# Queries of two heads in one block of 32 rows, split by multiplied copies

**Profiler page.** How to read it: one execution, slowest core, us unless ns; L and a number is a source line. 1 busy time by engine, 2 the same in 40 slices (tenths; PEclk the granted TensorE clock), 3 DMA queues, 4 the chain that set the end, 5 groups by cost and what they waited for, 6 DMA issues and landing times.

```text
span 523.9 us, 11803 instructions
## 1 busy us (share of the span) xinstructions
PE 506.7 (97%) x4221; PEld 488.5 (93%) x4221; DVE 317.3 (61%) x730; ACT 274.1 (52%) x441; POOL 257.3 (49%) x236
## 2 busy tenths in 40 slices
PE   9999999999999999999999999897899999999997
PEld 7899999999999999999999999786798899999997
DVE  3667777777777777777785455757346865122222
ACT  1566766667676767676764457653345652011111
POOL 2554747474747475757523368744412300145444
PEclk9999999999999999999999999999999999999999
DMA  6400000000000000000005300000500000500001
GB/s 153 123 2 1 1 2 0 0 0 0 0 0 0 0 0 0 0 0 0 0 1 230 133 2 2 0 1 20 207 1 4 3 0 4 242 0 1 0 1 45
DMA packets 6495, 15.45 MB, mean 29 GB/s; under 512 B 1424, under 2 KB 5311, under 8 KB 5696
## 3 DMA queue, kind: packets, MB, share of 16 engines
q1 hardware_dynamic: 6464, 15.03, 8.3%
HBM read 13.82 MB, written 1.20 MB: 29 GB/s over the span
## 4 chain that ended last, share of the span: by engine, by line
PE 84%; ACT 7%; DVE 4%; issue 4%; POOL 0%; ACTq 0%; DVEq 0%; POOLq 0%
PE ps L679 28%; PE ps L1022 7%; PE ps L730 6%; PE ps L687 5%; PE ps L689 5%; PE ps L688 5%; PE ps L661 4%; ACT early L1086 3%; PE ps L999 2%; PE ps L1000 2%; PE ps L1003 2%; PE ps L1002 2%; PE ps L1001 2%; PE ps L653 2%; PE ps L891 2%
## 5 line engine op out<-in xcount | busy, mean ns | idle before, releaser
L1255 POOL TENSOR_TENSOR rstd<-var,neg_half 128x4 f32<-128x4 f32 (+3 forms) x107 | 109.6, 1025 | 143.3 <-DVE var L1399 143.3
L1070 ACT ACTIVATE sq<-ps 128x512 f32<-128x512 f32 (+3 forms) x107 | 60.2, 562 | 113.2 <-PE ps L689 81.2
L679 PE MATMUL ps<-shared,x 128*128 128x128 f32 (+1 forms) x696 | 104.5, 298 | 0.4 <-ACT x L1077 0.4
L679 PEld LDWEIGHTS ps<-shared,x 128*128 128x128 f32 x696 | 93.6, 191 | 4.0 <-ACT x L1077 0.7
L679 PE MATMUL ps<-shared,early 128*128 128x128 f32 x672 | 89.7, 276 | 1.8 <-ACT early L1077 1.6
L1399 DVE TENSOR_REDUCE var<-sq 128x4 f32<-128x516 f32 (+3 forms) x107 | 68.3, 639 | 36.2 <-ACT sq L1070 35.8
L679 PEld LDWEIGHTS ps<-shared,early 128*128 128x128 f32 x672 | 82.9, 191 | 2.8 <-ACT early L1077 2.2
L1249 POOL TENSOR_TENSOR rstd<-vare,neg_half 128x10 f32<-128x10 f32 x40 | 80.3, 2008 | 7.5 <-DVE vare L1372 6.3
L1077 ACT ACTIVATE x<-ps,col 128x512 f32<-128x512 f32 (+3 forms) x96 | 71.4, 743 | 4.9 <-PE ps L730 4.8
L1406 DVE TENSOR_TENSOR yn<-ps,rstd 128x512 f32<-128x512 f32 (+3 forms) x107 | 68.2, 638 | 4.2 <-POOL rstd L1255 4.0
L1342 POOL TENSOR_TENSOR x<-x 128x384 f32<-128x384 f32 (+1 forms) x32 | 32.1, 1003 | 65.2 <-DMA x<-gate_table 32.6
(11 more groups left out here) (217 smaller groups left out, 927.5 us busy)
## 6 DMA issues: line engine op xcount, KB each, us to landing
x<-gate_table SPq DMA_DIRECT2D x1, 3072.0 KB, 9.5
shared<-in_down SPq DMA_DIRECT2D x1, 1728.0 KB, 7.8
wg_a<-in_gate SPq DMA_DIRECT2D x1, 1152.0 KB, 5.4
wg_b<-in_gate SPq DMA_DIRECT2D x1, 1152.0 KB, 7.8
wu_a<-in_up SPq DMA_DIRECT2D x1, 1152.0 KB, 10.1
wu_b<-in_up SPq DMA_DIRECT2D x1, 1152.0 KB, 12.3
shared<-in_x SPq DMA_DIRECT2D x2, 450.0 KB, 7.0
shared<-in_conv_w SPq DMA_DIRECT2D x1, 640.0 KB, 8.8
```

The costliest lines, as they stand in the source:

```text
L679: return nc.tensor.matmul(prod[g.bank][:, P * t:P * (t + wide)], src[:, P * frame:P * frame + P], cw[:, base + block:base + block + wide, ...
L1255: pool.tensor_tensor(rstd[:, g.par, 0:t], var[:, g.par, 0:t], neg_half[:, 0:t], ALU.pow).then_inc(rstd_done, 1)
```

**Timings so far.**

| what | value |
| --- | --- |
| time, median of 3 runs | 526.14 us (526.1 to 528.2) |
| the profiled execution: its time, its span | 525.68 us, 523.9 us |
| TensorE matmul busy | 506.7 us, 97% |
| TensorE weight load busy | 488.5 us, 93% |
| VectorE busy | 317.3 us, 61% |
| ScalarE busy | 274.1 us, 52% |
| GpSimd busy | 257.3 us, 49% |
| chain that ended last: TensorE, ScalarE, VectorE | 84%, 7%, 4% |
| granted TensorE clock, mean | 1.0 |

**Computes.**

```python
q = proj(Wq, bq)          # proj: (x @ W.T + b), split in 12 heads of 16
k = proj(Wk, bk)
v = proj(Wv, bv)
scores = jnp.einsum('bhqd,bhkd->bhqk', q, k) / jnp.sqrt(jnp.float32(D))
attn = jax.nn.softmax(scores + mask, axis=-1)
ctx = jnp.einsum('bhqk,bhkd->bhqd', attn, v)
return ctx.transpose(0, 2, 1, 3).reshape(B, S, E) @ Wo.T + bo
```

**Patch.** Heads 0 to 7 (groups 0 and 1) get their queries from a shared product "qq": the weights hold two heads in one block of 32 rows, head h of 0 to 3 in one half and head h + 4 in the other, and the halves exchanged for the odd clips. The product of even clips and that of odd clips go to two banks. Each is copied twice, once for each group, multiplied by a column of ones and zeros that keeps one half of every block: ScalarE copies the even clips and VectorE the odd ones. Group 2 and all keys stay as they were, except that group 1 has the halves of even and odd clips exchanged. The order of the groups and their waits follow, and the copy of the second batch's rows into `yT_b` comes before the third batch's copy into `yT_a`.

```diff
-QKV_FIRST = 6
-QKV_REST = (3, 3, 2, 2)
-REST = [("q", 0, 1, 4), ("q", 1, 1, 5), ("q", 2, 1, 6), ("v", 0, 0, 7), ("v", 1, 0, 4), ("k", 0, 1, 5),
-        ("k", 1, 1, 7), ("k", 2, 1, 6), ("v", 0, 1, 7), ("v", 1, 1, 4)]
+QKV_FIRST = 5
+QKV_REST = (3, 3, 1, 2)
+QQ_BANKS = ((4, 0), (4, 5))
+FIRST = [("qq", 0, 0, 4), ("k", 0, 0, 5), ("k", 1, 0, 6), ("q", 2, 0, 7), ("k", 2, 0, 2)]
+REST = [("qq", 0, 1, 4), ("k", 0, 1, 6), ("v", 0, 0, 7), ("v", 1, 0, 4), ("q", 2, 1, 5), ("k", 1, 1, 6), ("k", 2, 1, 6),
+        ("v", 0, 1, 7), ("v", 1, 1, 6)]
...
+        def two_heads(g, par):
+            return ps[:, QQ_BANKS[qkv_group(g)[2]][par], 0:HALF // 2]
+
+        def q_heads(g, c, par):
+            t = qkv_group(g)[2]
+            return (own_cols(qT[:, c, HALF * t:HALF * t + HALF], par),
+                    two_heads(g, par).rearrange("p (q t) -> p q t", t=FRAMES), half_rows(par ^ c))
...
+                elif what == "qq":
+                    for par in range(2):
+                        tok = slice(HALF * par + HALF // 2 * t, HALF * par + HALF // 2 * (t + 1))
+                        for k, y_rows in enumerate((yT_a, yT_m)):
+                            last = nc.tensor.matmul(two_heads(g, par), wq_sb[k][:, P * par:P * par + P], y_rows[:, tok],
+                                                    start=(k == 0), stop=(k == 1))
...
-            by_clip(1, slice(0, 2), copy, yT_b[0:E - P, :], turned_tokens(1)[1]).then_inc(yTa_ready, 1)
+                if k == 1:
+                    by_clip(k, slice(0, 2), copy, yT_b[0:E - P, :], turned_tokens(k)[1]).then_inc(yTa_ready, 1)
...
             def copy_group(g, copied):
                 act.wait_ge(qkv_done, g + 1)
-                qkv_copy(g, lambda o, i: nc.scalar.activation(o, i, ACT.Copy)).then_inc(copied, 1)
-            for g in range(0, QKV_FIRST, 2):
+                what = qkv_group(g)[0]
+                if what == "qq":
+                    for c in range(2):
+                        o, i, rows = q_heads(g, c, 0)
+                        last = nc.scalar.activation(o, i, ACT.Copy, scale=rows)
+                else:
+                    last = qkv_copy(g, lambda o, i: nc.scalar.activation(o, i, ACT.Copy))
+                last.then_inc(copied, 1)
+            for g in (0, 2, 3):
                 copy_group(g, qk_by_act)
...
+            def odd_clips(g, copied):
+                dve.wait_ge(qkv_done, g + 1)
+                for c in range(2):
+                    o, i, rows = q_heads(g, c, 1)
+                    last = nc.vector.tensor_scalar(o, i, rows, None, ALU.mult)
+                last.then_inc(copied, 1)
+
+            odd_clips(0, qk_by_dve)
+            for g in (1, QKV_FIRST - 1):
...
+                if step_a == 0:
+                    odd_clips(QKV_FIRST, rest_by_dve)
```

More of the change, by code:

```diff
@@ L370, in audio_tower @@
         wo_sb = sb("wo_sb", [P, 2, E])
-        pairs_raw, pairs_sb = sb("pairs_raw", [P, TT + 3 * KT]), sb("pairs_sb", [P, TT + 3 * KT], F32R)
+        pairs_raw, pairs_sb = sb("pairs_raw", [P, TT + 3 * KT + 2]), sb("pairs_sb", [P, TT + 3 * KT], F32R)
         wq_sb, wk_sb, wv_sb, wr_sb = (
@@ L471, in audio_tower @@
             sem(n) for n in ("ln_stats", "ln_norm", "ln_turned", "yTa_ready", "yTb_ready"))
-        qkv_done, qk_by_act, qk_by_dve, rest_copied = (
-            sem(n) for n in ("qkv_done", "qk_by_act", "qk_by_dve", "rest_copied"))
+        qkv_done, qk_by_act, qk_by_dve, rest_copied, rest_by_dve = (
+            sem(n) for n in ("qkv_done", "qk_by_act", "qk_by_dve", "rest_copied", "rest_by_dve"))
         scores_done, top_done, shifted, exp_done = (sem(n) for n in ("scores_done", "top_done", "shifted", "exp_done"))
@@ L514, in qkv_group, with half_rows @@
             if g < QKV_FIRST:
-                return "qk"[g // 3], g % 3, 0, (4, 5, 6, 7, 0, 2)[g]
+                return FIRST[g]
             return REST[g - QKV_FIRST]
+        def half_rows(k):
+            return pairs_raw[:, TT + 3 * KT + k:TT + 3 * KT + k + 1]
+        def two_heads(g, par):
[4 more added lines that the diff above has]
+                    two_heads(g, par).rearrange("p (q t) -> p q t", t=FRAMES), half_rows(par ^ c))
         def qkv_copy(g, copy):
@@ L887, in qkv @@
                         tok = slice(HALF * par + HALF // 2 * t, HALF * par + HALF // 2 * (t + 1))
-                        cols = slice(P * c + HD * (1 - par), P * c + HD * (1 - par) + P)
+                        at = P * c + HD * (par if c == 1 else 1 - par)
+                        cols = slice(at, at + P)
                         for k, y_rows in enumerate((yT_a, yT_m)):
@@ L903, in _ @@
                 qkv(g)
-            pe.wait_ge(qk_by_act, QKV_FIRST // 2)
-            pe.wait_ge(qk_by_dve, QKV_FIRST // 2)
+            pe.wait_ge(qk_by_act, 3)
+            pe.wait_ge(qk_by_dve, 3)
             def output(f):
@@ L911, in output @@
                 if f == 0:
-                    pe.wait_ge(rest_copied, 8)
+                    pe.wait_ge(rest_copied, 9)
                 tok = slice(FT * f, FT * f + FT)
@@ L919, in scores @@
                 if a == NT // 2:
-                    pe.wait_ge(rest_copied, 8)
+                    pe.wait_ge(rest_copied, 7)
+                    pe.wait_ge(rest_by_dve, 1)
                 wait(pe, shifted, a)
@@ L937, in turn_scores @@
                     pe.wait_ge(padded, PADS)
-                    pe.wait_ge(rest_copied, 6)
-                if a == 2:
-                    pe.wait_ge(rest_copied, 10)
+                    pe.wait_ge(rest_copied, 5)
                 wait(pe, att_copied, a)
@@ L951, in values @@
                 if a == 0:
-                    pe.wait_ge(rest_copied, 7)
+                    pe.wait_ge(rest_copied, 4)
                 if a == 1:
+                    pe.wait_ge(rest_copied, 8)
+                if a == NT // 2:
                     pe.wait_ge(rest_copied, 9)
@@ L974, in _ @@
                     for k in range(first, first + QKV_REST[step_a]):
-                        if k == 8:
+                        if k == 7:
                             pe.wait_ge(values_copied, 1)
-                        elif k == 9:
-                            pe.wait_ge(att_copied, 2)
                         else:
@@ L981, in _ @@
                             wait(pe, rest_copied, before[-1] if before else 0)
+                            if k == 4:
+                                pe.wait_ge(rest_by_dve, 1)
                         qkv(QKV_FIRST + k)
@@ L1163, in _ @@
             act.wait_ge(att_in, ATT_LOADS * 16)
-            nc.scalar.activation(pairs_sb[:, :], pairs_raw[:, :], ACT.Copy).then_inc(pairs_ready, 1)
+            nc.scalar.activation(pairs_sb[:, :], pairs_raw[:, 0:TT + 3 * KT], ACT.Copy).then_inc(pairs_ready, 1)
             for k in range(len(BATCHES)):
@@ L1204, in _ @@
                     for k in range(first, first + QKV_REST[step_a]):
-                        if k == 3:
+                        if k == 2:
                             act.wait_ge(padded, PADS)
@@ L1685, in add_output @@
                         join_stats(k)
-            def copy_group(g):
+            def odd_clips(g, copied):
[6 more added lines that the diff above has]
+            for g in (1, QKV_FIRST - 1):
                 dve.wait_ge(qkv_done, g + 1)
                 qkv_copy(g, nc.vector.tensor_copy).then_inc(qk_by_dve, 1)
-            for g in range(1, QKV_FIRST, 2):
-                copy_group(g)
             scores = ps[0:TT, 0:4, 0:3 * KT].rearrange("p r (c k) -> p r c k", k=KT)
@@ L1819, in by_head @@
     def by_head(w):
-        out = np.zeros((w.shape[0], HEADS, 32), f)
-        out[:, :, 0:HD] = w.reshape(w.shape[0], HEADS, HD)
-        return out.reshape(w.shape[0], HEADS * 32)
+        out = np.zeros((w.shape[0], w.shape[1], 32), f)
+        out[:, :, 0:HD] = w
+        return out.reshape(w.shape[0], w.shape[1] * 32)
     def beside(w, shared):
@@ L1835, in spread, with in_twos @@
     def spread(w, bias):
-        w = with_bias(w, bias)
+        w = with_bias(w, bias).reshape(E + 1, HEADS, HD)
         return np.concatenate([np.zeros((E + 1, HD), f), by_head(w)], axis=1)
+    def in_twos(w, bias):
+        w = with_bias(w, bias).reshape(E + 1, HEADS, HD)
+        a, b = w[:, 0:4], w[:, 4:8]
+        both = [np.stack(two, axis=2).reshape(E + 1, P) for two in ((a, b), (b, a))]
+        return np.concatenate(both + [np.zeros((E + 1, HD), f), by_head(w[:, 8:HEADS])], axis=1)
     token, column = np.arange(TT) // (2 * FRAMES), np.arange(3 * KT) % KT // FRAMES
@@ L1843, in layout @@
     pairs[:, 0:PAIRS_T, TT:] = np.where(np.arange(PAIRS_T)[:, None] == column[None, :], f(0), f(MASK))
+    upper = np.arange(P)[:, None] % 32 < HD
+    upper = upper.astype(f)
     heads = np.array([4 * (k % 3) + k // 3 for k in range(HEADS)])
@@ L1857, in layout @@
         "proj": a["L0_tok_proj_w"], "proj_b": np.tile(a["L0_tok_proj_b"], (P, 1)),
-        "wq": spread(a["L0_attn_Wq"].T, a["L0_attn_bq"]),
+        "wq": in_twos(a["L0_attn_Wq"].T, a["L0_attn_bq"]),
```

(2 more changed lines are left out.)

**Predicted.** The prediction took TensorE to set the pace where the change acts: 526.14 - 2.78 (matmuls) - 0.2 (earlier row copy) + 0.1 (wait) gave about 523.3 us, 8 times in 10 between 522.6 and 524.6 us.

**Outcome.** The changed kernel took 523.19 us (median of 6 runs, 521.97 to 525.43), the kernel before 526.31 us in the same comparison. With all 29 runs of the kernel before the median is 526.05 us, so the gain is 2.9 to 3.1 us. Executions of either kernel differ in their mean granted clock; those at 0.999 to 1.00 alone have medians of 523.24 us (3 runs of 6) and 526.06 us (16 of 29), 2.8 us apart. The profiled execution took 523.24 us and its span is 521.4 us, 2.5 us shorter than that of before.

The account below looks back on a forecast made before the run.

Parts of the forecast that it names:

- The removed matmuls: Query groups on TensorE: 8 matmuls fewer at 0.347 us each, 2.78 us saved.
- The saving: TensorE's query matmuls: 1.39 us saved ahead of the first scores and 1.39 us in the attention loop's steps.
- The third step of the attention loop: Keeps one key group instead of two: 4.48 us would become 3.09 us, against 3.30 us of VectorE work.
- a wait of up to 0.21 us: Third loop step: up to 0.21 us of the saving may become a wait, VectorE's work being 3.30 us.
- the 0.1 us: Added in the sum, 526.14 - 2.78 - 0.2 + 0.1; the third step's possible wait was up to 0.21 us.
- The larger number of copies: Merged groups: copies grow from one to two each on ScalarE and VectorE, beside the matmuls; nothing counted.
- The earlier copy of the second batch's rows: Before the last batch's copy: ScalarE done at 370.93 instead of 371.15, 0.2 us if VectorE's copies are not later.
- What follows the loop: Work hanging on this chain after the change should shift with it; no gain of its own counted.
- The strongest way to the other side: TensorE pauses, clock falls 1.0 to 0.5, 4 us of matmuls take 8: 527.3 us; slower by over 0.5%: 0.04.

**Why the prediction was right.**

The main cause is the one that was forecast: eight matmuls of 192 columns were taken from a stretch in which TensorE worked without a pause, but for the same 0.50 us ahead of the first scores before and after, and each returned its own length. The kernel fell from 526.3 to 523.2 us. When the changed kernel made each shared query product twice, with the order, the banks and the copies of the change, it took 525.78 us, and made three times 528.54 us. The chain of waits gives a matmul 0.327 us and eight of them 2.62 us, and the measured step was 2.59 us.

Point by point:

- The removed matmuls were put at 0.347 us each, 2.78 us in all. The true price is 0.327 us, and this term was mis-sized by 0.16 us. The forecast divided a piece of twelve matmuls, 4.16 us, by twelve. A piece that follows a wait, the scores or the values has a start that is paid once, about 0.2 us (its first group of four matmuls takes 1.50 to 1.54 us, a later one 1.31 us), and it stays when a later group goes. The forecast also read the 24 instructions of that piece as twelve matmuls and twelve weight loads. All 24 are matmul records, two for each float32 matmul, with 24 weight loads beside them; the price per matmul does not change by this. In the Trainium skill, "FP8 and Floating Point Precision", section "TensorE Precision Notes", a true float32 product takes four passes through the array; by that an estimate is 4 x 192 columns at 2.4 GHz, 0.32 us, and this trace agrees with 0.327 us at a granted clock of 1.00.
- The saving was expected half ahead of the first scores and half in the attention loop. It was 1.30 us ahead of them. In the loop it was 1.17 us, because the new order sets other work between the two value groups: together they took 2.81 us, apart they take 1.47 us each, 0.13 us more. The forecast had put nothing for this.
- The third step of the attention loop was expected to fall from 4.48 to 3.09 us and to run into VectorE, with a wait of up to 0.21 us, for which the sum held 0.1 us. It fell to 3.17 us; VectorE now goes from its last work of the step straight to the next maximum, but TensorE's next step is as long as before, 4.64 us, so the 0.1 us were not lost.
- The larger number of copies was counted as free. It is: with every multiplied copy made twice the kernel took 523.14 us, and the stretches to the first scores and through the third step kept their length, 7.27 and 13.26 us.
- The earlier copy of the second batch's rows was put at 0.2 us. It gave 0.15 us in the changed kernel, and 0.20 us on the chain when made alone.
- What follows the loop was expected to shift without change. Up to the experts it did: 23.15 and 23.13 us. In the experts 0.34 us more were gained, which the forecast did not have.

So the total of the forecast, 2.9 us, agrees with the measured 2.8 to 3.1 us partly by luck, because its errors cancel: the matmuls and the new order together give 2.47 us where 2.78 us were counted, while the 0.1 us held for a wait were not needed and the experts give 0.34 us that it did not foresee.

The strongest way to the other side was a fall of the granted clock, from 1.0 to 0.5, once steps paced by VectorE made TensorE pause. TensorE did not pause there, and in the profiles of both kernels the clock is 1.00 in every stretch around the change.

**What to carry to other kernels.**

Where the chain of waits shows one engine's pieces end to end with no wait between them, taking out an instruction returns its length, and extra work on engines that finish earlier costs nothing; making the suspected work twice shows both quickly. Price a removed instruction by the step between neighbours in the middle of a run, not by the mean of a whole piece, and count that splitting a run of like matmuls can pay the start again (here 0.13 us for the values, about 0.2 us for a query or key group behind the scores or the values, 0.02 us behind transposes).

**What the runs showed that was not expected.**

The experts' part became 0.34 us shorter though its code is the same. The chain of the kernel before, around the router, from the last router products to the next hidden product but some:

```profile
427.62 0.39 PE ps L1037 x2
...
431.55 0.50 ACT sq L1225
...
432.10 0.41 issue
432.51 0.57 DVE x L1726
...
433.12 0.44 PE ps L999
```

And the same in the kernel after, where that wait of VectorE is no longer on the chain:

```profile
425.51 0.39 PE ps L1061 x2
...
430.64 0.44 PE ps L1023
```

From the first of these pieces to the last it takes 5.50 us before and 5.13 us after. The 0.41 us stand between the end of ScalarE's piece and VectorE's start, where the profile names nothing that VectorE waited for. They stand there again when only the rows are copied earlier (5.50 us), and the step is 5.13 to 5.18 us in all three kernels that were built from the changed one. So in the six profiled executions, one of each kernel, the wait goes with the program; why is open, and was not tried.

The granted clock fell in one profiled execution, right behind the pause ahead of the first query matmul. With the shared product made three times, in a run of 530.8 us, the first shared piece took 5.83 us, where the same piece of the loop took 4.12 us. By window (columns as above), the 6.26 us before it and the piece itself:

```profile
366.00:372.26 6.26, 4.16 (x31) 3.15 (x31) 5.57 (x19) 4.31 (x9) 3.47 (x5) 1.00 0.27 67
372.26:378.09 5.83, 5.83 (x25) 5.83 (x26) 0.00 (x0) 0.00 (x0) 3.01 (x3) 0.71 0.82 298
```

The mean granted clock in the piece is 0.71 of 2.4 GHz. Narrower windows of the same trace show 0.50, the level of 1.2 GHz, from about 0.1 us after the start of its first matmul to about 375.8 us, and 1.00 from there; the matmuls follow each other every 0.64 us and then every 0.33 us. This cost 1.7 us. The added matmuls did not bring it about: the clock had fallen before the first matmul of the piece was done. Before it TensorE was busy 4.16 of 6.26 us and idle for the last 0.62 us. The stretch ahead of the first query matmul is much the same in all these kernels (3.38 busy of 5.06 us in the kernel before), and the five other profiled executions kept the clock at 1.00 after it; what decides is open. Nor is a lower mean clock peculiar to this kernel: 0.996 or 0.997 stands beside runs about 2 us above the median of the kernel before (528.16 to 528.26 us) and of the changed one (525.43 us), while 0.993 stands beside runs about 1.1 us below it (521.97 and 522.13 us of the changed one). No trace of those runs is kept, so where their clock fell is not shown.
